# Projection weights fetched during the feed-forward's last block, V fetched in pieces, and the spectral weight fold moved to query tiles 15 to 29

### What does this kernel compute?

```python
x = x + 0.5 * _L0_ffn_ref(_layernorm(x), W1, b1, W2, b2, scale)
# attention, one head of width 1024, t = 4096
h = _layernorm(x)
qkv = h @ c_attn_w.T + c_attn_b
q, k, v = jnp.split(qkv, 3, axis=-1)
q = q * cos + rotate_half(q) * sin
k = k * cos + rotate_half(k) * sin
scores = jnp.where(causal, jnp.einsum('bhqd,bhkd->bhqk', q, k), neg)
attn = jax.nn.softmax(scores, axis=-1) * e ** (-0.5)
o = jnp.einsum('bhqk,bhkd->bhqd', attn, v)
x = x + o @ c_proj_w.T + c_proj_b
x = x + 0.5 * _L0_ffn_ref(_layernorm(x), W1, b1, W2, b2, scale)
...
y = jnp.real(jnp.fft.ifft(jnp.einsum('bnd,do->bno', jnp.fft.fft(x), w)))   # w from w_freq_real, w_freq_imag
```

### What was edited?

The three weight loads move from the start of `phase_qkv` into `f0a`, behind the bias of its token tile 29 and the last product with `w1`, and write into `w1`'s own space, which stays allocated as `low`. V's weights are loaded in 8 column groups, and the folded weights later overwrite each group in place. The layer norm's transposes of the first four token tiles move in between the fold's matmuls, and ScalarE evacuates both halves of a fold group together. V is later read into the same space, two of 8 pieces at the start of the softmax phase and the others at query tiles 2, 6, ..., 22. The spectral fold goes to tiles 15, 17, ..., 29, and the queue issues Q and x of a tile ahead of the fold's transfers.

```diff
@@ -714,13 +714,29 @@
                 self.vector(h)
 
 
-def phase_qkv(g, kt, src):
+def load_projections(g, late):
+
+
+    wqk, wvs, wpj = late
+
+    def load(h, to):
+        for m in range(8):
+            h.dma_start(out=to[:, 16384 + m * 1024:17408 + m * 1024].rearrange(
+                            "p (k w) -> p k w", k=8),
+                        in_=g.dr["wv"].rearrange("(k p) d -> p k d", p=128)
+                        [:, :, m * 128:(m + 1) * 128]).then_inc(*wvs.inc)
+        h.dma_start(out=to[:, 24576:32768].rearrange("p (k d) -> p k d", k=8),
+                    in_=g.dr["wprojt"].rearrange("(k p) d -> p k d", p=128)).then_inc(*wpj.inc)
+        h.dma_start(out=to[:, 0:16384].rearrange("p (k d) -> p k d", k=8),
+                    in_=g.dr["wqkt"].rearrange("(k p) d -> p k d", p=128)).then_inc(*wqk.inc)
+    return load
+
+
+def phase_qkv(g, kt, low, wload, src):
 
 
     nc, sb, dr, ps = g.nc, g.sb, g.dr, g.ps
-    wqk = g.S("qkv_wqk", [128, 8 * 2048], BF16)
-    wv = g.S("qkv_wv", [128, 8 * 1024], BF16)
-    wvn, wpj = kt[:, 0:8192], kt[:, 8192:16384]
+    wqk, wv, wpj = low[:, 0:16384], low[:, 16384:24576], low[:, 24576:32768]
     ln = RowNorm(g, "qkv_ln", 32, src=src)
     xlt = [g.S(f"qkv_xlt{i}", [128, 8 * 512], BF16) for i in range(2)]
     cs = g.S("qkv_cs", [128, 2 * 1024], BF16)
@@ -732,7 +748,6 @@
     bvb = g.S("qkv_bvb", [128, 8 * 128], BF16)
 
     small = [dma_sig(g, f"qkv_small{i}", 1) for i in range(3)]
-    wload = [dma_sig(g, f"qkv_w_load{i}", 1) for i in range(3)]
     bvb_done = Sig(g, "qkv_bvb_done", 8)
     f_mm = Sig(g, "qkv_fold_mm", 8, 2)
     f_act = Sig(g, "qkv_fold_act", 8, 2)
@@ -750,14 +765,6 @@
     with nc.Block() as block:
         @block.gpsimd
         def _(h):
-            h.dma_start(out=wvn.rearrange("p (k d) -> p k d", k=8),
-                        in_=dr["wv"].rearrange("(k p) d -> p k d", p=128)).then_inc(*wload[0].inc)
-            h.dma_start(out=wpj.rearrange("p (k d) -> p k d", k=8),
-                        in_=dr["wprojt"].rearrange("(k p) d -> p k d", p=128)
-                        ).then_inc(*wload[1].inc)
-            h.dma_start(out=wqk[:, :].rearrange("p (k d) -> p k d", k=8),
-                        in_=dr["wqkt"].rearrange("(k p) d -> p k d", p=128)
-                        ).then_inc(*wload[2].inc)
             for t in range(4):
                 ln.root(h, t)
             for b in range(8):
@@ -825,18 +832,18 @@
 
         @block.tensor
         def _(h):
-            for t in range(4):
-                ln.turn(h, t, 6 + t % 2)
-            h.wait_ge(*wload[0](0))
-            h.wait_ge(*wload[1](0))
+            h.wait_ge(*wload[1].all)
+            h.wait_ge(*wload[2](0))
             for m in range(8):
+                if m in (4, 5, 6, 7):
+                    ln.turn(h, m - 4, 6 + m % 2)
                 for half in range(2):
                     n = m * 2 + half
                     if n >= 4:
                         h.wait_ge(*f_act((n - 4) // 2, n % 2))
                     for k in range(8):
                         mm = h.matmul(ps[n % 4][:, :],
-                                      wvn[:, k * 1024 + m * 128:k * 1024 + m * 128 + 128],
+                                      wv[:, m * 1024 + k * 128:m * 1024 + k * 128 + 128],
                                       wpj[:, k * 1024 + half * 512:k * 1024 + half * 512 + 512],
                                       start=(k == 0), stop=(k == 7))
                     mm.then_inc(*f_mm.inc)
@@ -847,7 +854,7 @@
                                   wpj[:, k * 1024 + half * 512:k * 1024 + half * 512 + 512],
                                   start=(k == 0), stop=(k == 7))
                 mm.then_inc(*b_mm.inc)
-            h.wait_ge(*wload[2](0))
+            h.wait_ge(*wload[0](0))
             h.wait_ge(*f_act(7, 1))
             h.wait_ge(*b_add(1))
             for b in range(8):
@@ -889,17 +896,17 @@
                              in_=ln.copy_in(t, 6 + t % 2),
                              func=AF.Identity).then_inc(*ln.copied.inc)
 
-            for t in range(4):
-                ln.normal(h, t)
-                if t > 0:
-                    copy(t - 1)
-            copy(3)
             for m in range(8):
+                if m in (3, 4, 5, 6):
+                    ln.normal(h, m - 3)
+                if m in (5, 6, 7):
+                    copy(m - 5)
+                h.wait_ge(*f_mm(m, 1))
                 for half in range(2):
                     n = m * 2 + half
-                    h.wait_ge(*f_mm(m, half))
                     h.activation(out=wv[:, m * 1024 + half * 512:m * 1024 + half * 512 + 512],
                                  in_=ps[n % 4][:, :], func=AF.Identity).then_inc(*f_act.inc)
+            copy(3)
             for b in range(8):
                 if b < 7:
                     for i in range(2):
@@ -956,7 +963,7 @@
                         ln.stats(h, b * 4 + 4 + i)
 
 
-def phase_softmax(g, kt, src, dst):
+def phase_softmax(g, kt, v, src, dst):
 
 
 
@@ -980,7 +987,6 @@
     two = lambda u: units[u][0] >= N1
     second = lambda u: units[u][1] > 0
 
-    v = g.S("sm_v", [128, 32 * 1024], BF16)
     q = g.S("sm_q", [128, 4 * 1024], BF16)
     p = g.S("sm_p", [128, 2 * 2048], BF16)
     pt = g.S("sm_pt", [128, 2 * 512], BF16)
@@ -995,7 +1001,7 @@
     fold = Sig(g, "sm_fold", 8, 4)
     flip = Sig(g, "sm_fold_flip", 2)
     fx_out = [dma_sig(g, f"sm_fold_store{i}", 4) for i in range(2)]
-    fold_at = {10 + 2 * k: k for k in range(8)}
+    fold_at = {15 + 2 * k: k for k in range(8)}
     BM, UM, NM, BS, US, CR, RS, CS = 0, 4, 5, 8, 12, 13, 14, 15
 
     def col(u, k, n=1):
@@ -1052,11 +1058,16 @@
                 h.tensor_tensor(x1[:, 513:1024], a[1][:, 513:1024], a[3][:, 513:1024],
                                 op=ALU.subtract).then_inc(*fold.inc)
 
-            for i in range(8):
+            def values(i):
                 h.dma_start(out=v[:, i * 4096:(i + 1) * 4096].rearrange("p (t d) -> p t d", t=4),
                             in_=dr["v_hbm"].rearrange("(t p) d -> p t d", p=128)
                             [:, i * 4:(i + 1) * 4, :]).then_inc(*v_in[i].inc)
+
+            values(0)
+            values(1)
             for t in range(NT):
+                if t % 4 == 2 and t < 24:
+                    values(t // 4 + 2)
                 h.wait_ge(*x_in[t % 4](t // 4))
                 h.tensor_tensor(x_of(t), x_of(t), g.attn_b[:, :], op=ALU.add).then_inc(*x_b.inc)
                 if t in fold_at:
@@ -1066,6 +1077,15 @@
         def _(h):
             h.dma_start(out=fs[:, :], in_=dr["dft_sign"]).then_inc(*fs_in.inc)
             for t in range(NT + 2):
+                if t < NT:
+                    if t >= 4:
+                        h.wait_ge(*s_mm(of_unit[last_of[t - 4]][-1]))
+                    h.dma_start(out=q[:, (t % 4) * 1024:(t % 4) * 1024 + 1024],
+                                in_=dr["q_hbm"][t]).then_inc(*q_in[t % 4].inc)
+                    if t >= 4:
+                        h.wait_ge(*x_out[t % 4](t // 4 - 1))
+                    h.dma_start(out=x_of(t), in_=src[t * 128:(t + 1) * 128, :]
+                                ).then_inc(*x_in[t % 4].inc)
                 if t - 1 in fold_at:
                     k = fold_at[t - 1]
                     h.wait_ge(*fold(k, 3))
@@ -1078,15 +1098,6 @@
                         h.dma_start(out=fw[:, i * 1024:(i + 1) * 1024],
                                     in_=dr[f"dft_w{i}"][k * 128:(k + 1) * 128, :]
                                     ).then_inc(*fw_in[i].inc)
-                if t < NT:
-                    if t >= 4:
-                        h.wait_ge(*s_mm(of_unit[last_of[t - 4]][-1]))
-                    h.dma_start(out=q[:, (t % 4) * 1024:(t % 4) * 1024 + 1024],
-                                in_=dr["q_hbm"][t]).then_inc(*q_in[t % 4].inc)
-                    if t >= 4:
-                        h.wait_ge(*x_out[t % 4](t // 4 - 1))
-                    h.dma_start(out=x_of(t), in_=src[t * 128:(t + 1) * 128, :]
-                                ).then_inc(*x_in[t % 4].inc)
                 if t >= 2:
                     h.wait_ge(*o_add(t - 2, 1))
                     h.dma_start(out=dst[(t - 2) * 128:(t - 1) * 128, :], in_=x_of(t - 2)
@@ -2556,18 +2567,21 @@
         phase_init(g)
         g.retire()
         x0, xa, xb = g.dr["x0"], g.dr["xa_hbm"], g.dr["xb_hbm"]
+        wload = [g.keep(dma_sig(g, f"projection_load{i}", n)) for i, n in enumerate((1, 8, 1))]
         with g.room():
-            Ffn0(g, "f0a", x0, xa, g.S("f0a_w1", [128, 8 * 4096], BF16)).run()
-            g.retire()
-        with g.room():
+            low = g.S("low", [128, 8 * T], BF16)
+            with g.room():
+                Ffn0(g, "f0a", x0, xa, low, load_projections(g, wload)).run()
+                g.retire()
             kt = g.S("kt", [128, 8 * T], BF16)
             g.S("attn_b", [128, 1024])
             g.attn_b = g.sb["attn_b"]
             with g.room():
-                phase_qkv(g, kt, xa)
```

(4 more changed lines are left out.)

### What does the profiler show before the change?

One profiled execution on the slowest core, in us unless ns is written; L12 is line 12 of the kernel. 1 busy time (PEld: TensorE's weight loads), 2 busy tenths in 40 slices (PEclk: granted clock), 3 DMA queues, 4 the chain that ended last, 5 costly groups with the idle time before them and its releaser, 6 DMA issues. The chain is left out here.

```text
span 4707.6 us, 69091 instructions; the slowest of 8 cores (4683.4 to 4707.6 us)
## 1 busy us (share of the span) xinstructions
PE 4251.1 (90%) x24076; PEld 2112.2 (45%) x24076; DVE 1776.9 (38%) x3210; ACT 1498.3 (32%) x2289; POOL 1382.8 (29%) x1300
## 2 busy tenths in 40 slices
PE   6999999969996999799999999899899948888888
PEld 2444444424443444344444444444466624444444
DVE  5411111016553454471111100444145435666664
ACT  2222222112221222222222221444344445554544
POOL 1111111015543420002111111333000036777775
PEclk8999999979997999899999999999999959999999
DMA  7511111163327431282111113633212161222221
GB/s 226 181 54 59 59 54 54 41 121 119 114 95 241 170 109 47 79 280 96 54 63 66 56 45 113 154 128 124 98 50 55 55 190 63 90 82 84 84 82 59
DMA packets 168237, 470.35 MB, mean 100 GB/s; under 512 B 26176, under 2 KB 50752, under 8 KB 167264
## 3 DMA queue, kind: packets, MB, share of 16 engines
q1 hardware_dynamic: 149056, 430.01, 27.0%
q0 software_dynamic: 18848, 35.93, 3.8%
HBM read 342.76 MB, written 140.18 MB: 103 GB/s over the span
## 5 line engine op out<-in xcount | busy, mean ns | idle before, releaser
L554 PE MATMUL p<-sb_f0b_xlt,sb_mamba_xlt 128*128 128x512 bf16 x2048 | 451.3, 382 | 17.3 <-DVE sb_mamba_xlt L654 9.0
L554 PE MATMUL p<-sb_f0a_xlt,sb_f0a_w 128*128 128x512 bf16 x2048 | 450.3, 382 | 17.7 <-DVE sb_f0a_w L654 9.3
L583 PE MATMUL p<-sb_f0a_w,sb_f0a_ht 128*128 128x512 bf16 x1792 | 390.9, 379 | 2.5 <-DVE sb_f0a_xr L687 2.5
L583 PE MATMUL p<-sb_f0b_w,sb_f0b_ht 128*128 128x512 bf16 x1792 | 390.9, 379 | 0.5 <-DVE sb_f0b_xr L687 0.3
L609 ACT ACTIVATE sb_f0a_ht<-p,sb_f0a_b 128x512 bf16<-128x512 f32 x256 | 175.9, 687 | 523.2 <-PE p L554 523.2
L609 ACT ACTIVATE sb_f0b_ht<-p,sb_f0b_b 128x512 bf16<-128x512 f32 x256 | 175.9, 687 | 515.8 <-PE p L554 515.7
L554 PEld LDWEIGHTS p<-sb_f0b_xlt,sb_mamba_xlt 128*128 128x128 bf16 x2048 | 200.5, 98 | 264.0 <-issue 29.0
L554 PEld LDWEIGHTS p<-sb_f0a_xlt,sb_f0a_w 128*128 128x128 bf16 x2048 | 200.3, 98 | 263.6 <-issue 28.4
L1114 PE MATMUL p<-sb_kt,sb_sm_q 128*128 128x512 bf16 (+3 forms) x1152 | 247.7, 374 | 35.9 <-DMA sb_sm_q<-q_hbm 35.8
L583 PEld LDWEIGHTS p<-sb_f0a_w,sb_f0a_ht 128*128 128x128 bf16 x1792 | 174.2, 98 | 210.8 <-issue 3.4
L583 PEld LDWEIGHTS p<-sb_f0b_w,sb_f0b_ht 128*128 128x128 bf16 x1792 | 174.3, 98 | 208.4 <-issue 0.9
(11 more groups left out here) (280 smaller groups left out, 6730.2 us busy)
## 6 DMA issues: line engine op xcount, KB each, us to landing
sb_sd_xs<-xs_hbm SPq DMA_DIRECT2D x32, 560.0 KB, 4.3
sb_f0a_ln_xin<-x SPq DMA_DIRECT2D x32, 512.0 KB, 5.4
sb_f0a_xr<-x SPq DMA_DIRECT2D x32, 512.0 KB, 4.4
xa_hbm<-sb_f0a_xr SPq DMA_DIRECT2D x32, 512.0 KB, 2.7
sb_qkv_ln_xin<-xa_hbm SPq DMA_DIRECT2D x32, 512.0 KB, 4.6
sb_sm_x<-xa_hbm SPq DMA_DIRECT2D x32, 512.0 KB, 7.2
xb_hbm<-sb_sm_x SPq DMA_DIRECT2D x32, 512.0 KB, 3.0
sb_sm_fold_w<-dft_w SPq DMA_DIRECT2D x32, 512.0 KB, 6.3
```

Of the source, the lines that this page charges most:

```text
L554: mm = h.matmul(ps[n % 4][:, :], self.w1[:, k * 4096 + ht * 128:k * 4096 + ht * 128 + 128], xl[:, k * 512:(k + 1) * 512], start=(k == 0), ...
L583: mm = h.matmul(ps[4 + half][:, :], self.ht[:, k * 512 + i * 128:k * 512 + i * 128 + 128], self.w2[:, k * 1024 + half * 512:k * 1024 + hal ...
```

### How fast was the old version?

| | us |
|---|---|
| median of 3 executions | 4713.19 (4710.6 to 5405.51) |
| profiled execution: its time, its span on the slowest core | 4709.17, 4707.6 |
| spans of the 8 cores | 4683.4 to 4707.6 |
| TensorE busy with matmuls, all phases | 4251.1 (90%) |
| VectorE, ScalarE, GpSimd busy | 1776.9, 1498.3, 1382.8 |
| 966 to 1014 us: TensorE busy of 48.00 | 4.12, granted clock 0.55, DMA share 0.92 |
| 1014 to 1070 us: TensorE busy of 56.00 | 54.58, granted clock 0.96, DMA share 0.49 |
| 1600 to 1650 us: TensorE busy of 50.00 | 44.65, granted clock 0.97, DMA share 0.35 |
| 1700 to 1900 us: TensorE busy of 200.00 | 200.00, granted clock 1.00, DMA share 0.20 |

### What was expected?

TensorE was taken to bound the kernel, idle where it waits for transfers. 31 us at the handover plus 20 in the softmax phase make 51 us, so 4662 us, with a range of 4640 to 4694.

### What happened to the run time?

The edit saved 1.2% of the run time.

The changed kernel takes 4653.7 us (median of 4 executions, 4647.84 to 4938.39) against 4711.9 us before (four executions, one more than in the table above); the ratio is 0.9875, with an interval of [0.9852, 0.9897]. In one of the four executions of either kernel, and in many of the experiments, cores of one or both dies ran for a while at a lower granted clock; the ratio leaves those executions out, and the experiments are told by stretches of the trace that such a lapse doesn't touch.

The account below looks back on a forecast made before the run.

Parts of the forecast that it names:

- The handover: Between feed-forward and projections: weight loads issued near 909 us let the projections start near 1017.5, 31 us gained.
- The fold was to start near 975: At the handover: the fold starts soon after the barrier, near 975 us, the last store ending some us later.
- 8 us were added: In the weight fold, on top of 34.5 us: 4 for the transposes now inside it, 4 for late token tiles.
- The softmax phase: TensorE's nine waits for Q, 35.8 us in all: about 20 us of them expected gone.
- the first, 8.8: Softmax phase: the longest wait for Q, 8.8 us, is likely the first tile's load and stays.
- only moved: Softmax phase: the spectral fold's GpSimd work just changes place; no gain was counted for it.
- The cause named for these waits: Softmax phase: the other 27.0 us of waits for Q come from V's 8 MB and the fold's loads.
- The way to slower: V's weights at the handover: eight pieces at 23.1 us each, projections start near 1152, 103 us later; 4796 us total.

### Why was the prediction right, and where its parts were off?

**The main cause.** The change took waits off TensorE's path in two places, and each gave about half of the 58.2 us (4711.9 to 4653.7). At the handover from the feed-forward to the projections, the weights are loaded under the feed-forward's last product: the time from its last matmul to the first of the projections fell from 81.8 to 52.5 us (medians of the 8 cores), and with the loads alone put back it was 90.3. In the softmax phase the first 19 query tiles fell from 240.2 to 210.4 us. Some 24 us of that lie in tiles 0 to 15, where TensorE had waited for Q, which came late beside V's 8 MB and the spectral fold's loads, and behind the latter on its queue; 5.5 us lie in tiles 15 to 19 (82.0 to 76.5), where TensorE had waited for VectorE, held up by GpSimd's fold additions. With V fetched whole again the 19 tiles took 221.6, and with the fold's tiles and the queue's order put back 231.6, so V in pieces gave 11.2 us and the moved fold 21.2; their sum, 32.4, is 2.6 more than both gave together.

**The handover (forecast 31 us, measured 29.3).** The prediction let the loads start near 909 us, land near 951 and 975, and the projections start near 1017.5. The trace has 909.65, 949.6, 977.8 and 1016.46. Two steps inside were off, and that they cancelled was luck. The fold was to start near 975, because the last store would be a little slower; it started at 979.5, because the barrier between the phases waited for the last weight load. In all 8 cores the next phase began 1.4 us behind that load's landing, and with the weights of Q and K issued behind the barrier the fold started 4.8 us behind the last matmul instead of 15.9. And 8 us were added for the transposes inside the fold and for late token tiles; fold and transposes together took 36.7 us, only 2.4 more than the fold alone before. The tiles were not late because the weights had landed before their loads were issued (3.4 us in the median). With Q's and K's weights in flight at that moment they took 10.5 us, and all that the earlier start had gained was lost (52.4 us). How much of the 36.7 the new order of the transposes costs or saves was not tried by itself.

**The softmax phase (forecast 20 us, measured 29.8).** This is the mis-sized term. The prediction counted waits: 35.8 us for Q, of which the first, 8.8, would stay and some 20 would go. On the slowest core of each kernel that is what happened: 15.4 us are left, with the first tile's 8.2 as the longest. In the median of the 8 cores the waits for Q behind the first score fell by 17.4 us (25.5 to 8.1), and TensorE's whole idle time up to tile 19 by 19.4 (36.4 to 17.0). The prediction put two terms at nothing.

The larger one is the clock. The same matmuls took 10.0 us less busy time (203.7 to 193.7), because TensorE had run parts of them at the lower of its two levels (1.2 instead of 2.4 GHz) after its waits. Up to tile 5 the granted clock was 0.64 of full speed before, over the next three stretches 0.90, 0.98 and 0.98; now it is 0.69 and then 1.00 in all three. On core 4 of the kernel before, TensorE waits from 1489.8 to 1494.6 us, from 1515.7 to 1520.7 and from 1618.1 to 1622.4. The granted clock is 0.50 from 1493 to 1499, from 1520.3 to 1523.7 and from 1623 to 1626, and 1.00 in the stretches between (1466 to 1492, 1500 to 1520, 1524 to 1622, 1627 to 1690). A wait thus cost about half as much again as its own length here: 29.8 us for 19.4 us of idle time. The Trainium skill (TensorE: Matmul & The Clock Gate, Part 1) says that an idle array goes to 1.2 GHz and a busy one back to 2.4; the trace agrees, with 1.00 over 200.00 us in which TensorE stayed busy (1700 to 1900 us of the kernel before).

The smaller one is the fold's GpSimd work, which the prediction called only moved. In tiles 15 to 19 of the kernel before, no core waits for Q; all 8 wait 3.9 to 5.0 us for VectorE (4.5 in the median, 1.2 in the changed kernel). The timeline of core 4 shows how (L1045 and L1046 are additions of the fold, L1231 and L1238 work on one column, L1243 on a whole tile):

```profile
1612.91 2.34 POOL L1045 TENSOR_TENSOR sb_sm_fold_w<-sb_sm_fold_w 128x1024 f32<-128x1024 f32 x1
...
1613.51 1.77 DVE L1231 SCALAR_TENSOR_TENSOR sb_sm_st<-sb_sm_st 128x1 f32<-128x1 f32 x1 [0.17 <-DVE sb_sm_st L1216]
1615.21 2.35 POOL L1046 TENSOR_TENSOR sb_sm_fold_w<-sb_sm_fold_w 128x1024 f32<-128x1024 f32 x1
...
1615.91 1.67 DVE L1238 TENSOR_TENSOR sb_sm_st<-sb_sm_st 128x1 f32<-128x1 f32 x1
...
1617.82 2.29 DVE L1243 SCALAR_TENSOR_TENSOR sb_sm_x<-sb_sm_o,sb_sm_st,sb_sm_x 128x1024 f32<-128x1024 f32 x1 [0.24 <-DVE sb_sm_st L1238]
...
1622.38 3.31 PE L1148 MATMUL p<-sb_sm_v,sb_sm_pt 128*128 128x512 bf16 x8 [4.32 <-DVE sb_sm_pt L1209]
```

The two operations on one column, 0.22 and 0.16 us in their medians, each end within 0.1 us of an addition of GpSimd's; the one on a whole tile takes 2.29 us instead of 1.28. The copy that TensorE waits for stands behind them on VectorE. No run leaves the additions out alone, so what they cost by themselves was not tried.

**The cause named for these waits.** The prediction put the waits for Q down to V's 8 MB and to the fold's loads, and both held. It did not see that the fold worked in three ways. Its 2 MB a step share the DMA engines with Q: with the fold back at tiles 10 to 24 and Q issued first, tiles 9 to 15 took 76.9 us instead of 69.0. Q stood behind the fold on one queue, issued 6.8 us behind a tile's store instead of 0.4: with that order put back too, tiles 5 to 9 took 37.8 us instead of 30.6. And GpSimd's additions held up VectorE: in that last kernel tiles 15 to 19 took 81.2 us instead of 76.5, but 75.8 and 75.9 in the two cores where the additions began only once VectorE was at the last of those operations. With the fold among the long tiles the same order cost 1.1 us from tile 9 to 31.

**The way to slower.** It supposed that each of the eight pieces of V's weights could take as long as the whole load did. They did not: all eight had landed 23.0 us behind the first one's issue, and the second weights landed 39.9 us behind it (909.65 to 949.6), after 42.8 with one large load before. The loads did crowd the block they moved into, but not its end: its last matmul ended at 963.8 us, after 964.3 before (medians of the 8 cores).

**The time.** 4662 was forecast and 4653.7 measured. The 8.3 us between them are mostly the softmax phase's 9.8 more up to tile 19, less the handover's 1.7.

### What carries over to other kernels?

When a wait for a transfer is taken away, count the matmuls behind it as well: read the granted clock of the stretch and price what they lose at the lower level, not only the idle time. A load that was issued early was free here only as far as it landed before the next barrier, and issued behind the barrier it competed with the first loads of the next phase; so look at both before you choose. On a queue that also feeds the critical engine, put that engine's loads ahead of the background work and put the background work where a step of the main work takes longer than its transfers. Background arithmetic is not free because its engine is idle: look whether the operations of the engine that feeds the critical one get longer beside it.

### What was not expected of the hardware?

- The barrier of all engines waited for a load that GpSimd had issued and that nothing in the ending phase used: the next phase began 1.4 us behind its landing in all 8 cores. With that load issued behind the barrier, the next phase began 1.0 us behind the last store, as it did before the change. Which part of the barrier waits was not tried.
- Cutting one load of 2 MB into eight, with destination rows of 256 bytes instead of 2 KB, raised the packets of the program from 168237 to 175517 and cost no time that can be seen (39.9 us to the end of the load behind it, after 42.8; the two did not share the DMA engines with the same transfers). The Trainium skill (DMA: Bandwidth & Descriptors, Specifications) puts the least transfer for the full rate at 512 bytes; here, with the load under other work, the measurement doesn't show the difference.
- The feed-forward's last store of 512 KB took 2.6 us before and 9.5 us with weights in flight on the other queue. The Trainium skill (DMA: Bandwidth & Descriptors, Queues, rings and completion order) says that an engine takes turns between the queues that have work for it, and the stretched store agrees.
- An operation of VectorE on a single column, 0.16 to 0.22 us in the median, took up to 2.3 us beside an addition of GpSimd's (2.35 us) and ended with it.
